# A GNN layer on one core: one tile of every fourth group gathered by column sums, and a reordered prologue

## The chip, the core and the metric

The kernel runs on one core of a Trainium2 chip. The metric is the device time of one execution in microseconds. The engines are TensorE (PE, with its weight loads as PEld), VectorE (DVE), ScalarE (ACT), GpSimd (POOL) and SyncE (SP); DMAs are issued from SP's, ACT's and POOL's queues.

## What is computed

One graph layer over 12,500 nodes with 64 features and 200,000 edges with 41 features. `dst` is sorted, `src` is random.

```python
total_edge = concatenate([x[src], x[dst], edge_feats], axis=-1)      # 200000 x 169
nbr_filter = sigmoid(bn(total_edge @ W1.T + b1, g1, bt1))            # batch norm over all edges
nbr_core   = softplus(bn(nbr_filter, g2, bt2))
agg        = segment_sum(nbr_filter * nbr_core, dst, num_segments=12500)
out        = layernorm(x + x + bn(agg, g3, bt3))
```

## The kernel before, in words

The matrix product is split: z = P[src] + Q[dst] + E W_e, with P = x W_src and Q = x W_dst + b1 made once per node. Edges are worked in 195 groups of 1,024 (two halves of 512 columns, features on partitions: half 0 on partitions 0 to 63, half 1 on 64 to 127), and one ragged rest. The program is four blocks one after the other: the prologue with the gather loop, a pass for the second norm, a pass for the segment sums, and the last norm. The change is in the first block alone.

Prologue. SP loads the index lists, weights, x in seven blocks (`x_in`) and the norms' parameters one DMA after another (lines 259 to 276), then writes the cast `dst` and the lowest `dst` of each half to DRAM and reads them back (279 to 290). For each block PE multiplies q (line 410) and p (414) in two parts each, DVE adds b1 to q (544), ACT copies p (479), and ACT's queue stores both tables (481, 483). POOL meanwhile gathers rows of x itself for the first four groups, which PE transposes and multiplies by `w_rows` (450, 453). SP enters the loop when all of q is stored and the flag is set (359 to 362).

Gather loop, with four buffers (S = 4) for most tiles. For a group g, in slot g mod 4:
- SP (`load`): waits for z of group g-4, stores the near one-hots of g-4 (303), loads the spread `dst` row for g-2 (310), the edge features (325) and two windows of 84 rows of q at an offset read into a register (330, 331).
- POOL (`gather`, line 377): waits for the index list of the group (`idx_ready`) and for z of g-4, then issues 8 indirect DMAs, each gathering 128 rows of 64 numbers of `p_table` into `rows`: 4 tiles x 2 halves.
- DVE (`group`, `near_of`): compares `dst` with the window's nodes into one-hots (584), waits for z, copies the index list of g+4 (516), takes the norm's statistics of the copied z (601), makes the near one-hots (576).
- PE (`group`): window product of one-hots and edge features (423), waits for `gathered`, then adds the four gathered tiles through the identity (456), which sets `z_ready`.
- ACT (`copy_z`): copies z from PSUM to `z_sb` (494) and issues its store to `edge_mem` (497).

From group 160 on SP also fetches 20 chunks of three groups back for the next block, one ahead of each group's loads (`fetch_ahead`), into `agg` and `s_all`, which the loop doesn't use before.

Of the kernel before, what the change touches and what calls it, by code (L numbers as in the profile page):

```python
# [17 lines left out]
P = 128  # L18
# [14 lines left out]
WIN = 84  # L33
# [3 lines left out]
PARTS_OF_BLOCK = [slice(0, 4), slice(4, PAIRS)]  # L37

# [69 lines left out]
def build(nc, xt, x_nodes, src_t, src_r, dst_t, dst_r, dst_h, dst_hr, e_main, e_ragged,  # L108
          x, w_dst, w_src, w_edges, b1, g1, bt1, g2, bt2, g3, bt3, out):
    ctx = ExitStack()  # L110
    with ctx:
# [57 lines left out]
        with stage:  # L169
# [3 lines left out]
            S = 4  # L173
# [5 lines left out]
            xg = [spare[:, s * HALF:(s + 1) * HALF] for s in range(2)]  # L179

# [51 lines left out]
            projected, q_biased = sem("projected"), sem("q_biased")  # L232
            p_projected, p_copied, p_stored = sem("p_projected"), sem("p_copied"), sem("p_stored")
# [15 lines left out]
            FETCH_AT = GROUPS // S * S - 32  # L249
# [3 lines left out]
            summed_up = sem("summed_up")  # L253

# [3 lines left out]
            def _(sp):  # L258
# [4 lines left out]
                sp.dma_start(w_rows[:], w_src).then_inc(w_in, 16)  # L263
# [5 lines left out]
                sp.dma_start(src_idx_r[:], src_r).then_inc(w_in2, 16)  # L269
                for s in range(S):  # L270
                    for h in range(2):
                        sp.dma_start(with_w[s][WIN:, h, :], w_edges).then_inc(w_in2, 16)
                sp.dma_start(with_w_all[WIN:], w_edges).then_inc(w_in2, 16)
                for n, v in enumerate((g1, bt1, g2, bt2, g3, bt3)):
                    for h in range(2):
                        sp.dma_start(gb[h * F:(h + 1) * F, n:n + 1], v.rearrange("(f a) -> f a", a=1)).then_inc(w_in2, 16)
# [15 lines left out]
                def fetch_ahead(n):  # L292

                    c = C_SLOTS + n
                    for s in range(S):
                        sp.wait_ge(z_stored[s], 16 * (-(-((c + 1) * CHUNK - s) // S)))
                    sp.dma_start(early[n] if n < EARLY else s_in[n - EARLY], chunk_of(c)).then_inc(z_ahead, 16)
# [15 lines left out]
                def load(g, s, size, general):  # L314
# [932 lines left out]
```

## Time and profile before

| | us |
|---|---|
| median of three runs | 2885.55 (2884.30 to 2888.51) |
| the profiled execution | 2888.72 |
| its span, first to last instruction | 2886.8 |

| engine | busy us (share) | instructions |
|---|---|---|
| PE | 1097.1 (38%) | 6592 |
| DVE | 958.5 (33%) | 1765 |
| ACT | 581.7 (20%) | 547 |
| POOL | 1743.4 (60%) | 1678 |

The costliest group of instructions is the indirect DMA of line 377, 1,532 on `p_table` with 1,445.1 us busy and 844.9 us idle before them. Times are microseconds from the span's start; DMA issues, register work and waits of an engine's queue are not counted as busy. "Idle before, releaser" says what ended the idle time; "issue" is time for which the profile shows no wait.

### The profile page before, as it was taken

How to read it: one execution, taken by the hardware profiler on the slowest of the kernel's cores; microseconds unless marked ns; L12 is line 12 of the kernel's file. 1: busy time of each engine (PE TensorE's matmuls, PEld its weight loads, DVE VectorE, ACT ScalarE, POOL GpSimd, SP SyncE). 2: the span in 40 equal slices, each digit the busy share in tenths (PEclk: the TensorE clock that was granted, in tenths of full speed). 3: DMA queues.
4: the chain of work that ended last, by engine and by line, in shares of the span. 5: the costliest groups of instructions: out<-in, count | busy, mean ns of one | idle time of the engine just before them, and what ended most of it. 6: DMA issues, size and time to landing. Idle time of an engine off the chain costs nothing. (4 is left out here: it accounts for less than half of the span.)

```text
span 2886.8 us, 27646 instructions
## 1 busy us (share of the span) xinstructions
PE 1097.1 (38%) x6592; PEld 665.9 (23%) x6592; DVE 958.5 (33%) x1765; ACT 581.7 (20%) x547; POOL 1743.4 (60%) x1678
## 2 busy tenths in 40 slices
PE   3332333233323333333333333333333320377777
PEld 3111112111111111111111111111111110266673
DVE  2222222121222222222222122122221249899896
ACT  1000000000000000000000000000000039799984
POOL 4566666666666666666666666666666621375764
PEclk7556555565565655555555555555655555699998
DMA  6443343333434434333334343345553329688742
GB/s 193 116 115 100 106 115 110 102 106 98 117 105 107 115 99 116 108 104 106 110 102 118 106 113 101 106 143 170 175 167 106 111 61 374 224 278 271 249 146 91
DMA packets 256468, 393.95 MB, mean 136 GB/s; under 512 B 80304, under 2 KB 132982, under 8 KB 256118
## 3 DMA queue, kind: packets, MB, share of 16 engines
q1 hardware_dynamic: 176114, 284.24, 30.6%
q0 software_dynamic: 50048, 51.30, 10.0%
q10 hardware_dynamic: 30240, 57.64, 5.4%
q8 instruction: 28, 0.46, 0.1%
q14 instruction: 38, 0.31, 0.0%
HBM read 297.82 MB, written 95.17 MB: 136 GB/s over the span
## 5 line engine op out<-in xcount | busy, mean ns | idle before, releaser
L377 POOL DMA_INDIRECT rows<-p_table,idx x1532 | 1445.1, 943 | 844.9 <-issue 499.4
L423 PE MATMUL z_ps<-into_z,with_w 128*64 128x512 f32 (+1 forms) x784 | 381.2, 1072 | 1508.1 <-issue 1027.5
L516 DVE COPY idx<-src_idx 128x8 int32 (+1 forms) x195 | 34.4, 178 | 1634.0 <-remote 1156.1
L494 ACT ACTIVATE z_sb<-z_ps 128x512 f32<-128x512 f32 x196 | 116.7, 596 | 2126.9 <-remote 1404.5
L423 PEld LDWEIGHTS z_ps<-into_z,with_w 128*64 128x64 f32 x784 | 56.3, 198 | 1565.5 <-issue 1092.7
L456 PEld LDWEIGHTS z_ps<-ident,rows 128*128 128x128 f32 x1532 | 335.4, 323 | 304.9 <-issue 304.9
L456 PE MATMUL z_ps<-ident,rows 128*128 128x128 f32 x1532 | 387.4, 432 | 0.0
L845 POOL TENSOR_TENSOR h_buf<-h_buf,s_all 128x1536 f32<-128x1536 f32 x66 | 223.4, 3423 | 91.8 <-ACT h_buf L819 91.8
L584 DVE TENSOR_TENSOR into_z<-d_in,node_ps 84x1024 f32<-84x1024 f32 x196 | 236.0, 1204 | 44.2 <-DMA d_in<-dst_f 40.0
L601 DVE BATCH_NORM_STATS2 stats<-z_sb 128x512 f32 (+1 forms) x196 | 135.7, 692 | 133.1 <-ACT z_sb L494 76.8
L856 PE MATMUL sum_ps<-near,h_rows 128*64 128x84 f32 x3128 | 152.8, 244 | 50.5 <-DVE agg L908 42.3
L856 PEld LDWEIGHTS sum_ps<-near,h_rows 128*64 128x64 f32 x3128 | 128.6, 140 | 76.2 <-issue 68.7
L916 DVE COPY h_rows<-turn_ps 128x512 f32<-128x512 f32 x196 | 129.7, 687 | 14.3 <-PE turn_ps L866 10.4
L866 PE MATMUL turn_ps<-ident,h_buf 128*128 128x128 f32 (+1 forms) x782 | 107.5, 291 | 26.3 <-POOL h_buf L845 26.3
L831 ACT ACTIVATE h_buf<-s_all,bn 128x1536 f32<-128x1536 f32 x66 | 108.1, 1638 | 0.1
L715 DVE BATCH_NORM_STATS2 stats<-s_all 128x6 f32<-128x512 f32 (+1 forms) x171 | 101.9, 676 | 0.4 <-ACT s_all L690 0.2
L866 PEld LDWEIGHTS turn_ps<-ident,h_buf 128*128 128x128 f32 (+1 forms) x782 | 90.8, 149 | 33.4 <-issue 13.9
L908 DVE TENSOR_TENSOR agg<-agg,sum_ps 64x84 f32 x392 | 93.5, 238 | 15.3 <-PE sum_ps L856 7.5
L819 ACT ACTIVATE h_buf<-h_buf 128x1536 f32<-128x1536 f32 x66 | 96.9, 1468 | 2.1
L576 DVE TENSOR_TENSOR near_one<-q_ps,rel 128x336 f32<-128x336 f32 x195 | 95.6, 490 | 0.0
L690 ACT ACTIVATE s_all<-s_all,bn 128x1536 f32<-128x1536 f32 x57 | 92.2, 1660 | 11.7 <-DMA s_all<-edge_mem 11.7
L812 ACT ACTIVATE s_all<-s_all,bn 128x1536 f32<-128x1536 f32 (+1 forms) x54 | 84.1, 1636 | 0.1
(129 smaller groups left out, 493.9 us busy)
## 6 DMA issues: line engine op xcount, KB each, us to landing
s_all<-edge_mem SPq DMA_DIRECT2D x110, 768.0 KB, 6.6
d_in<-dst_f SPq DMA_DIRECT2D x195, 336.0 KB
edge_mem<-z_sb ACTq DMA_DIRECT2D x195, 256.0 KB
into_z<-e_main SPq DMA_DIRECT2D x195, 176.0 KB
near_mem<-near_one SPq DMA_DIRECT2D x195, 168.0 KB
near<-near_mem SPq DMA_DIRECT2D x65, 504.0 KB, 4.5
rows<-p_table,idx POOLq DMA_INDIRECT x1532
with_w<-q_table SPq DMA_DIRECT2D x392, 21.0 KB
```

Source lines behind the costliest of these rows:

```text
L377: gp.indirect_dma_start(out=rows[s][0:size.tile, t, h, :], out_offset=None, in_=table, in_offset=bass.IndirectOffsetOnAxis(ap=idx[s][0:siz ...
L423: mm = pe.matmul(z_ps[s % 2][h * F:(h + 1) * F, 0:w], which(h)[0:height], into_z[s][0:height, h, 0:w], start=first, stop=False)
L456: mm = pe.matmul(z_ps[s % 2][:, t * size.tile:(t + 1) * size.tile], edges(t), eye, start=False, stop=(t == size.tiles - 1))
L494: act.activation(z_sb[s][:, 0:size.half], z_ps[s % 2][:, 0:size.half], ACT.Copy).then_inc(z_copied, 1)
L584: v.tensor_tensor(hot[s][:, :, 0:size.half], d_in[s % 2][:, :, 0:size.half], node_col[0:WIN, bass.ds(g * 2, 2)].rearrange("p (h a) -> p h ...
L601: v.bn_stats(stats[:, bass.ds(g, 1), :].rearrange("p a k -> p (a k)"), z_sb[s][:, 0:size.half]).then_inc(z_counted, 1)
L715: ins = v.bn_stats(stats[:, bass.ds(c * CHUNK + k, 1), :].rearrange("p a k -> p (a k)"), s_in[s][:, k, :])
L831: act.activation(m.cols(h_buf[m.slot % H]), m.cols(s_in[m.slot]), ACT.Exp, scale=bn2[:, 0:1], bias=bn2[:, 1:2]).then_inc(raised, 1)
L845: gp.tensor_tensor(m.cols(h_buf[m.slot % H]), m.cols(h_buf[m.slot % H]), m.cols(s_in[m.slot]), ALU.mult).then_inc(h_ready, 1)
L856: mm = pe.matmul(sum_ps[k][h * F:(h + 1) * F, 0:WIN], h_rows[m.slot % 2][0:n.tile, k, t, h * F:(h + 1) * F], hots[0:n.tile, h * n.tiles + ...
L866: mm = pe.transpose(turn_of(m, k)[0:m.size.tile, t, :], h_buf[m.slot % H][:, k, t * m.size.tile:(t + 1) * m.size.tile], ident[:])
L916: v.tensor_copy(h_rows[m.slot % 2][:, k][at], turn_of(m, k)[at]).then_inc(rows_ready, 1)
```

## The change

Column sums. For group 3 of every turn of four, in turns 3 to 42 (`HAND`), the last tile of 128 edges is no longer gathered by DMA: POOL issues 6 DMAs instead of 8. Two tables stay in SBUF for this, x transposed for half 0 (`low_table`, in `s_all`, other partitions zero) and for half 1 (`high_table`, in `agg`). A column of the tile's input is the sum of one column of each, at offsets read into registers. The 128 columns are spread over the four groups of the turn: in each, DVE makes 20 and ACT 12, into `xh`. In group 3 PE multiplies `xh` by `w_rows` into z, after both counts are there. The lists lie in DRAM in the order in which they are read; SP loads 64 numbers of them in each group.

The tables are loaded by SP in 16 pieces each while groups 4 to 11 are loaded, after p is stored. Because they occupy the buffers of the fetch-ahead, that moves from group 160 to group 175. The loops of all engines are cut into three (turns before, with and after the sums).

Prologue. PE makes all of q, then all of p, and ACT stores in that order. `w_rows`, `src_idx_r`, the norms' parameters (now one array) and the edge weights are loaded from ACT's queue in eight DMAs; they were 23 on SP's.

```diff
+SLOTS = 4
+BY_DVE, BY_ACT = 20, 12
+HAND = range(3, 43)
+PIECES = 16
...
+            low_table = s_all[:].rearrange("p s k w -> p (s k w)")[:, 0:N_PAD]
+            high_table = agg
+            hand_idx = [sb(f"hand_idx{s}", [1, 2 * P // S], I32) for s in range(S)]
+            xh = sb("xh", [P, P])
...
-            FETCH_AT = GROUPS // S * S - 32
+            FETCH_AT = HAND.stop * S + D_LAG + 1
...
@@ sync
+                def load_tables(n):
+                    if n == 0:
+                        sp.wait_ge(p_stored, 16 * BLOCKS)
+                        sp.wait_ge(places_made, 2)
+                    w = N_PAD // PIECES
+                    for table, x_t in ((low_table, x_low), (high_table, x_high)):
+                        sp.dma_start(table[:, n * w:(n + 1) * w], x_t[:, n * w:(n + 1) * w]).then_inc(tables_in, 16)
+
+                def load_hand(s, turn):
+                    part = WITH_HAND.part(s, turn)
+                    sp.wait_ge(by_dve, part)
+                    sp.wait_ge(by_act, part)
+                    sp.dma_start(hand_idx[s][:], hand_src[bass.ds(turn, 1), s]).then_inc(hand_loaded[s], 16)
...
+                    if isinstance(g, int) and S <= g < S + PIECES // 2:
+                        load_tables(2 * (g - S))
+                        load_tables(2 * (g - S) + 1)
...
+                    if hand_turn is not None:
+                        load_hand(s, hand_turn)
@@ gpsimd
-                    for t in range(size.tiles):
+                    for t in range(tiles):
@@ tensor
-                pe.wait_ge(w_in, 48)
+                pe.wait_ge(w_in, 32)
...
+                pe.wait_ge(w_in2, (4 + S) * 16)
+                for n in range(BLOCKS):
+                    for i, part in enumerate(PARTS_OF_BLOCK):
                         after(pe, p_copied, 2 * n + i - 1)
...
+                        if by_dma < size.tiles:
+                            pe.wait_ge(by_dve, turns.part(s, turn) + S)
+                            pe.wait_ge(by_act, turns.part(s, turn) + S)
+                            mm = pe.matmul(z_ps[s % 2][:, by_dma * P:], w_rows[:], xh[:], start=False, stop=True)
@@ scalar
+                def gather_by_hand(s, turn):
+                    act.wait_ge(hand_loaded[s], 16 * (turn - HAND.start + 1))
+                    act.sem_inc(bumps, 1)
+                    _, places = nc.values_load_multi_w_load_instructions(
+                        hand_idx[s][:, 2 * BY_DVE:], engines=[mybir.EngineType.Activation], min_val=0, max_val=N_NODES - 1,
+                        skip_runtime_bounds_check_because="src holds rows of x")
+                    for j in range(BY_ACT):
+                        col = s * P // S + BY_DVE + j
+                        ins = act.activation(xh[:, col:col + 1], low_table[:, bass.ds(places[2 * j], 1)], ACT.Identity,
+                                             bias=high_table[:, bass.ds(places[2 * j + 1], 1)])
+                    ins.then_inc(by_act, 1)
...
+                    if turns.by_hand:
+                        gather_by_hand(s, turn)
                     copy_z(g, s, turn, size)
@@ vector
+                def gather_by_hand(s, turn):
+                    v.wait_ge(hand_loaded[s], 16 * (turn - HAND.start + 1))
+                    v.sem_inc(bumps, 1)
+                    for first in range(0, BY_DVE, BY_DVE // 2):
+                        _, places = nc.values_load_multi_w_load_instructions(
+                            hand_idx[s][:, 2 * first:2 * first + BY_DVE], engines=[mybir.EngineType.DVE], min_val=0, max_val=N_NODES - 1,
+                            skip_runtime_bounds_check_because="src holds rows of x")
+                        for j in range(BY_DVE // 2):
+                            col = s * P // S + first + j
+                            ins = v.tensor_tensor(xh[:, col:col + 1], low_table[:, bass.ds(places[2 * j], 1)],
+                                                  high_table[:, bass.ds(places[2 * j + 1], 1)], ALU.add)
+                    ins.then_inc(by_dve, 1)
...
+                    if hand_turn is not None:
+                        gather_by_hand(s, hand_turn)
                     if more:
                         v.wait_ge(z_ready, g + 1)
                         indices(g + S, s)
```

## Rows read from the trace of the kernel before

**Rows 1.** POOL in 40 slices (tenths busy); stretches view: busy us of each engine.

```profile
POOL 4566666666666666666666666666666621375764
...
core 0: us, PE busy (x) PEld busy (x) DVE busy (x) ACT busy (x) POOL busy (x), PEclk, DMA share, GB/s
960.00:1200.00 240.00, 77.33 (x240) 40.41 (x240) 48.09 (x80) 11.94 (x20) 152.89 (x163) 0.60 0.39 109
```

**Rows 2.** Grouped lines of POOL, 240 to 1,920 us: busy, mean ns, idle, releasers.

```profile
L377 POOL DMA_INDIRECT rows<-p_table,idx x1146 | 1081.1, 943 | 603.3 <-issue 374.2 <-DVE idx L516 229.1
```

**Rows 3.** Timeline of POOL around a stop: start, duration, instruction, idle before.

```profile
1080.65 0.94 POOL L377 DMA_INDIRECT rows<-p_table,idx  x1 [0.30 <-issue]
1086.76 0.94 POOL L377 DMA_INDIRECT rows<-p_table,idx  x1 [5.17 <-DVE idx L516]
```

**Rows 4.** Timeline of DVE and PE before and at that stop.

```profile
1056.54 0.17 DVE L516 COPY idx<-src_idx 128x8 int32 x1 [4.20 <-issue]
...
1063.57 0.17 DVE L516 COPY idx<-src_idx 128x8 int32 x1 [4.20 <-issue]
...
1065.37 1.20 DVE L584 TENSOR_TENSOR into_z<-d_in,node_ps 84x1024 f32<-84x1024 f32 x1
...
1068.53 2.08 PE L456 MATMUL z_ps<-ident,rows 128*128 128x128 f32 x8
...
1085.73 0.17 DVE L516 COPY idx<-src_idx 128x8 int32 x1 [19.15 <-remote]
```

**Rows 5.** Single lines: count, ns min/median/max, first and last start.

```profile
L934 DVEq TENSOR_LOAD <-base_c x66: 530/808/840, 2504.2 to 2820.8; - x66
...
L908 DVEq FUSED_REGOPS  x392: 53/55/71, 2509.5 to 2822.7; - x196
...
L1192 DVE TENSOR_TENSOR bn<-tmp,gb x3: 159/159/161, 2359.8 to 2842.5; 128x1 f32<-128x1 f32 x3
...
L509 ACT ACTIVATE tmp<-tmp x1: 202/202/202, 2359.4 to 2359.4; 128x1 f32<-128x1 f32 x1
```

**Rows 6.** Timeline of the prologue: an indirect DMA beside a cast of DVE.

```profile
9.26 2.07 POOL L377 DMA_INDIRECT rows<-x,idx  x1 [0.30 <-issue]
9.72 1.49 DVE L523 CAST s_all<-s_all 78x2560 f32<-78x2560 int32 x1 [3.90 <-DMA dst_ri<-dst_hr]
```

**Rows 7.** Timeline of SyncE's queue, before and after the stop: two issues merged.

```profile
1066.62 7.71 SPq L331 DMA_DIRECT2D with_w<-q_table  x2
...
1086.92 1.96 SPq L331 DMA_DIRECT2D with_w<-q_table  x2
```

**Rows 8.** Grouped lines of DVE, 240 to 1,920 us: the one-hot comparison.

```profile
L584 DVE TENSOR_TENSOR into_z<-d_in,node_ps 84x1024 f32<-84x1024 f32 x144 | 174.0, 1208 | 35.0 <-DMA d_in<-dst_f 30.9 <-issue 4.1
```

**Rows 9.** The stretches view, in the stretch of the fetch-ahead.

```profile
1920.00:2160.00 240.00, 81.38 (x252) 42.59 (x252) 49.03 (x81) 11.94 (x20) 155.39 (x165) 0.58 0.59 175
```

**Rows 10.** Timeline of the prologue, all engines.

```profile
46.60 0.94 POOL L377 DMA_INDIRECT rows<-x,idx  x1 [0.30 <-issue]
52.15 0.56 DVE L544 TENSOR_TENSOR agg<-q_ps,b_all 128x384 f32<-128x384 f32 x1 [28.99 <-remote]
...
60.05 1.06 PE L410 MATMUL q_ps<-w_q,agg 128*128 128x128 f32 x8
...
64.27 0.69 DVE L544 TENSOR_TENSOR agg<-q_ps,b_all 128x512 f32<-128x512 f32 x1 [1.01 <-PE q_ps L410]
...
67.40 0.69 DVE L544 TENSOR_TENSOR agg<-q_ps,b_all 128x512 f32<-128x512 f32 x1 [1.01 <-PE q_ps L410]
...
74.73 0.76 SPq L310 DMA_DIRECT2D d_in<-dst_f  x2
...
81.98 1.98 PE L423 MATMUL z_ps<-into_z,with_w 128*64 128x512 f32 x4 [12.38 <-DMA with_w<-q_table]
...
88.86 0.94 POOL L377 DMA_INDIRECT rows<-p_table,idx  x1 [41.32 <-DVE idx L516]
```

More of the change, by code:

```diff
@@ L253, in build, with __init__, tiles_by_dma, gathered @@
             summed_up = sem("summed_up")
+            class Turns:
+                def __init__(self, first, stop, by_hand, before):
+                    self.first, self.stop, self.by_hand, self.before = first, stop, by_hand, before
+                def tiles_by_dma(self, s, size=FULL):
+                    return size.tiles - (1 if self.by_hand and s == S - 1 else 0)
+                def gathered(self, s, turn, size=FULL):
+                    done = self.before[s] + (turn - self.first) * 2 * self.tiles_by_dma(s)
+                    return 16 * (done + 2 * self.tiles_by_dma(s, size))
+                def part(self, s, turn):
+                    return (turn - self.first) * S + s + 1
+            def following(first, stop, by_hand, turns=None):
+                before = [0] * S
+                if turns:
+                    before = [turns.before[s] + (turns.stop - turns.first) * 2 * turns.tiles_by_dma(s) for s in range(S)]
+                return Turns(first, stop, by_hand, before)
+            EARLIER = following(0, HAND.start, False)
+            WITH_HAND = following(HAND.start, HAND.stop, True, EARLIER)
+            LATER = following(HAND.stop, R_TURN, False, WITH_HAND)
+            HAND_DONE = (len(HAND) + 1) * S
+            def all_turns(eng, body, stop=R_TURN):
+                for s in range(S):
+                    body(s, s, 0, EARLIER)
+                for turns in (EARLIER, WITH_HAND, LATER):
+                    if turns.by_hand:
+                        eng.wait_ge(tables_in, 2 * PIECES * 16)
+                    with eng.Fori(max(turns.first, 1), min(turns.stop, stop)) as i:
+                        for s in range(S):
+                            body(i * S + s, s, i, turns)
             blk = stage.enter_context(nc.Block())
@@ L369, in _, with gather @@
             def _(gp):
-                def gather(g, s, size, table):
+                def gather(g, s, size, table, tiles):
                     gp.wait_ge(idx_ready, g + 1)
@@ L424, in window, with group @@
                     return mm
-                def group(g, s, turn, size, general):
+                def group(g, s, turn, turns, size, general):
                     w = size.half
@@ L441, in group @@
                             window(s, w, lambda h: with_w_all, WIN, False).then_inc(win_used, 1)
-                    pe.wait_ge(gathered[s], turn * 2 * TILES * 16 + 2 * size.tiles * 16)
+                    pe.wait_ge(gathered[s], turns.gathered(s, turn, size))
                     def edges(t):
@@ L1224 @@
     w_dst = np.zeros((2, F, 2, F), w1.dtype)
-    w_edges = np.zeros((E_ROWS, F), w1.dtype)
-    w_edges[:EDGE_F] = w1[:, 2 * F:].T
+    w_edges = np.zeros((E_ROWS, 2, F), w1.dtype)
+    w_edges[:EDGE_F] = w1[:, 2 * F:].T[:, None]
+    norms = np.stack([np.concatenate([a["L0_gnn_" + k]] * 2) for k in ("g1", "bt1", "g2", "bt2", "g3", "bt3")], axis=1)
     for h in range(2):
```

101 lines of the change are left out of this document (56 added, 45 removed).

## The prediction

> **What bounds the kernel now.** I read the page's slices first, to cut the run into stages, and then the busy time of each engine in one even stretch of the long first stage, the gather loop over 195 groups. Of 240 us GpSimd (POOL) is busy 153, PE 77, VectorE (DVE) 48, ScalarE (ACT) 12; the DMA engines stand at 0.39 [rows 1]. The slices show POOL at five to six tenths from the third to the 32nd of 40 [rows 1]: the loop fills four fifths of the span, and the change touches nothing behind it.
>
> Next the grouped lines of POOL alone, over a stretch in which the loop runs evenly, 240 to 1,920 us. There 1,146 indirect DMAs were issued [rows 2]. 1,680 us / 1,146 = 1.466 us for each, so 11.73 us for a group of eight. Of the 1.466 us, 0.943 are the instruction and 0.53 are idle: 374.2 us "issue", 229.1 us in waiting for the copy of the index list [rows 2].
>
> The timeline shows what these two are. Within a run POOL is busy 0.94 us and idle 0.30 for each DMA [rows 3]; with rounding a pitch of 1.247 us. So eight cost 9.98 us, and this is fixed cost per instruction. Then it stops: after the DMA that ends at 1081.59 the next begins at 1086.76, released by the index copy, which may only come when PE has summed the group four back [rows 3]. That copy waited 19.15 us for "remote" and came 4.1 us after POOL had stopped, though PE's row for that group starts at 1068.53; the two copies before it are 7.03 us apart [rows 4]. I can't name the mechanism, but the pattern is clear: the ring of DVE, PE and ACT needs 7.0 us for a group when rows are there, POOL needs 9.98, and stalls add (11.73 - 9.98) = 1.75 us. POOL's number of DMAs is the term to shorten; DVE, ACT and PE have spare time.
>
> **The change, part by part.**
>
> (1) 80 gathers fewer. In turns 3 to 42, group 3 of each turn of four gathers three tiles instead of four: 2 DMAs x 40 turns = 80. If only their issue goes: 80 x 1.244 us (0.943 + 0.30) = 99.5 us. If the stalls shrink in proportion: 80 x 1.466 = 117.3 us. I take 99.5, since a stall follows the end of a run, not the DMA. A turn is then 30 DMAs, 37.3 us, or 9.3 us for a group.
>
> (2) Column sums on DVE. In 160 groups DVE gets, between the one-hot comparison of a group and its next index copy, two register loads of 20 values and 20 additions of a column, each with two register addresses. Nearest rows: a load of six values takes 0.81 us and one of two 0.53 [rows 5], so 0.07 us a value and 1.79 us for 20 (an estimate from these rows; flat would be 0.81). An addition of 128x1 is 0.159 us and a register operation 0.055 [rows 5]. A column costs between 0.1 us, if these overlap as on L908, and 0.159 + 2 x 0.055 = 0.27 us in series. I take 0.2. In the ring, the comparison starts 1.80 us after the index copy and takes 1.20 [rows 4], so sums begin at 3.0 us. With the first load hidden: 3.0 + 1.79 + 20 x 0.2 = 8.8 us to the next copy; from below 3.0 + 0.81 + 2 = 5.8; from above, nothing hidden, 3.0 + 3.58 + 5.4 = 12.0. At 8.8 it is over the ring's 7.0 but under POOL's 9.3, and where the copy waits for POOL's stop anyway it is free. I charge 12 us for catching up more slowly after stalls; bounds 0 and the case of rival B. If the cover goes (no stalls, POOL quicker), each group costs 8.8 instead of 7.0 us.
>
> (3) Column sums on ACT. One load of 24 values, 0.53 + 22 x 0.07 = 2.1 us, and 12 activations of 128x1 at 0.202 us [rows 5] = 2.4, perhaps 3.7 with their register work. ACT is busy 12 us for 20 groups, 0.6 us of a group's 11.7 [rows 1], and sits in front of the same wait. Queued behind are only its own copy and store. It is done before PE is, in 7.0 us, so it costs nothing; without that cover, 5.8 us a group.
>
> (4) PE. One multiplication replaces four passes of the same tile; nothing. In group 3 of a turn it waits for DVE and ACT of that same group. The sums end about 8.8 us after the previous copy, PE without them is done at 7.0; 40 x 1.8 = 72 us if no stall covered it. It is inside the 12 us above; 72 stays as an upper bound.
>
> (5) Port. The additions read both operands from SBUF. A row shows that DVE can hold POOL up: an indirect DMA beside a 1.49 us cast took 2.07 instead of 0.94 us [rows 6]. DVE's loop work today, with one SBUF operand each, leaves the mean at 0.943 [rows 2]. Bounds: 0 and one addition on each of 1,200 DMAs, 0.159 x 1,200 = 191 us. I take 5, nearer the loop's own rows.
>
> (6) SyncE's queue. Each of 160 groups gains two waits and one index load between the dst row load and the edge load. Both waits are for sums four groups back, long done. But in POOL's long runs this queue creeps: the same pair of table loads takes 7.71 us beside a run and 1.96 just after it [rows 7]. DVE waited 30.9 us in 144 groups for these loads [rows 8]. Bounds 0 and as much again, 34; I take 6.
>
> (7) Tables: 32 transfers, 2 x 128 x 12,544 x 4 bytes = 12.8 MB, go out from SyncE's queue in groups 4 to 11, ahead of loads that the loop needs. The present fetch-ahead, 15.7 MB in 20 groups, left the pace as it was: 20 activations on ACT in 240 us, as in the other stretch, at a DMA share of 0.59 instead of 0.39 [rows 1, 9]. 12.8 MB in 8 groups would add about 0.4, to 0.8. Bounds 0 and, all of it exposed at that stretch's 175 GB/s [rows 9], 73 us; I take 8, near the end that this stretch stands for. The fetch-ahead moves to the last 20 groups and is still issued four groups before its data are waited for: nothing; uncovered, one transfer of 0.79 MB at 175 GB/s, 4.5 us.
>
> (8) Prologue. 23 small DMAs leave SyncE's queue, eight go to ACT's. But the queue does not hold the prologue: DVE sits until 52.15 before its next q block, while POOL issues its x gathers up to 47.5 us [rows 10]. After that, blocks of q and p together come every 3.13 us (64.27, 67.40), SyncE starts the loop at 74.73, PE its first group at 81.98, POOL at 88.86 [rows 10]. Eight of a block's 14 passes take PE 1.06 us [rows 10], so q alone is 1.86 us a block, five blocks 9.3 instead of 15.7: SyncE starts 6 us earlier. All of p now comes after q, 7 x 1.86 = 13 us, from about 63 to 76, and the first group waits for it: it starts near 77, 5 us earlier. Bounds -9 and +3; I take -5.
>
> Sum: -99.5 + 12 + 5 + 6 + 8 - 5 = -73.5 us. The profiled execution took 2,888.7 us (span 2,886.8); 2,888.7 - 73.5 = 2,815.2. It lies 3.2 above the median of the runs, so the forecast is **2,812 us**. Best case, every bound from below: -117.3 - 9, 2,760.
>
> **Rivals.**
>
> A. The stalls grow by what the gathers lose. The copy comes only after POOL has stopped [rows 4]; if that cycle, not the DMAs, sets the pace, stalls go from 1.75 to 2.4 us a group and nothing is saved. For: releases follow the stop by 3 to 4 us. Against: the runs between stops are POOL's own time. Time: 2,885.6 - 5 + 8 = 2,888.
>
> B (other side). DVE becomes the bound. Place: the queue between comparison and index copy; behind it wait POOL, bn_stats and the store. Price: with both loads in series and c us a column, 3.0 + 3.58 + 20c. It decides from 11.73, so from c = 0.26. At 0.30 a group takes 12.58, (12.58 - 11.73) x 160 = +136, 3,022 us. For: 0.27 is the upper bound in (2), no row has a load of 20 or an address from two registers in this loop, and SyncE's queue creeps beside POOL. Against: DVE's own rows keep their length in the stretch in which that queue creeps [rows 4].
>
> C. The port. 0.08 us more for each of 1,200 DMAs is +96: 2,812 - 5 + 96 = 2,903. It decides from about 78/1,200 = 0.065 us.
>
> **How the numbers follow.** Forecast 0.70, between 2,760 and 2,875. A 0.08, of which 0.06 ends within 0.2% and 0.02 below. B 0.15, C 0.07, both slower. About 0.2% (5.8 us) is what a measurement of this kernel tells from no change. Faster 0.72, same 0.06, slower 0.22. Below 2,760 I leave 0.04; the upper end must take in C and the near part of B, 2,940, with 0.1 above.
>
> **What would show it.** Right: 1,452 indirect DMAs on p_table, still 0.94 us each, and a turn of about 44 us between 300 and 2,000 us; DVE's additions in 5 to 6 us a group; POOL's waits still on the index copy, about 1.7 us a group. Step 2 is wrong if DVE's index copy starts right behind the last sum in most groups; 5, if POOL's mean rises above 0.97; 6, if DVE waits much over 31 us for dst rows; 7, if groups 8 to 15 are slower than the rest; 8, if POOL's first p gather is not near 84. The forecast as a whole fails if POOL is no longer the one that runs without pause between stops.

## The result and the profile after

The change makes the kernel slower: 3,037.7 us in the median of the runs (3,028.8 to 3,046.0) against 2,884.9 for the kernel before beside it (2,879.9 to 2,888.5), a ratio of 1.053 with a 95% interval of 1.051 to 1.055. The forecast was 2,812 us. The profiled execution took 3,036.3 us, its span 3,034.2.

Where the time came from can be read from ScalarE's copies of z, one for each group. The table gives when the copy of a group starts in the two profiled executions, and the us per group between them.

| | before | after |
|---|---|---|
| copy of group 4 | 131.6 | 122.9 |
| copy of group 12 | 220.1 | 218.4 |
| copy of group 172 | 2,107.0 | 2,254.9 |
| copy of group 195 (the last) | 2,355.7 | 2,502.3 |
| us a group, 12 to 172 (column sums after) | 11.79 | 12.73 |
| us a group, 172 to 195 | 10.81 | 10.75 |
| from the last copy to the end | 531.1 | 532.0 |

The prologue is 8.7 us shorter at group 4, and the loop with the sums is 149.6 us longer: nearly all of the loss lies there. POOL, which should have had less to do, has longer stops. First the row of slices of the page after, then the grouped lines of 300 to 1,920 us (columns: busy us, mean ns of one; idle us before, with releasers).

```profile
POOL 4565555555555555555555555555566641177674
...
L442 POOL DMA_INDIRECT rows<-p_table,idx x957 | 904.5, 945 | 716.1 <-DVE idx L617 443.0 <-issue 273.1
L691 DVE TENSOR_TENSOR xh<-s_all,agg 128x1 f32 x2544 | 370.0, 161 | 808.5 <-issue 803.9
L591 ACT ACTIVATE xh<-s_all,agg 128x1 f32 x1533 | 315.1, 282 | 515.7 <-issue 515.5
L699 DVE TENSOR_TENSOR into_z<-d_in,node_ps 84x1024 f32<-84x1024 f32 x127 | 153.9, 1212 | 73.7 <-issue 51.4 <-DMA d_in<-dst_f 22.1
L617 DVE COPY idx<-src_idx 128x8 int32 x127 | 24.7, 194 | 37.9 <-issue 21.3 <-PE z_ps L529 8.8 <-remote 0.8
```

POOL's indirect DMA is as long as before, 945 ns against 943 [rows 2]. What grew is its idle time behind the index copy: 443.0 us in 1,620 against 229.1 in 1,680 [rows 2]. Of DVE's new line only 370 us are additions; 803.9 us are idle time that ends with "issue": nothing the profile shows was waited for. A column costs (370.0 + 808.5) / 2,544 = 0.46 us with its share of the register loads. Before all its other instructions together DVE is idle for only 131.4 of the 1,620 us. So DVE's own chain has become as long as a group: in the mean of 124 groups the comparison starts 1.99 us after the index copy and takes 1.21, and from its end to the next index copy, with the sums between, it is 9.54 us. That makes 12.74 us, and a group takes 12.73. The timeline around one stop shows how (start, duration, instruction, idle before).

```profile
1021.09 0.16 DVE L691 TENSOR_TENSOR xh<-s_all,agg 128x1 f32 x1 [3.04 <-issue]
1022.07 0.94 POOL L442 DMA_INDIRECT rows<-p_table,idx  x1 [0.30 <-issue]
1022.49 0.16 DVE L691 TENSOR_TENSOR xh<-s_all,agg 128x1 f32 x1 [1.24 <-issue]
1023.32 0.94 POOL L442 DMA_INDIRECT rows<-p_table,idx  x1 [0.30 <-issue]
1023.89 0.16 DVE L691 TENSOR_TENSOR xh<-s_all,agg 128x1 f32 x1 [1.24 <-issue]
1024.56 0.94 POOL L442 DMA_INDIRECT rows<-p_table,idx  x1 [0.30 <-issue]
1025.29 0.16 DVE L691 TENSOR_TENSOR xh<-s_all,agg 128x1 f32 x1 [1.24 <-issue]
1026.68 0.16 DVE L691 TENSOR_TENSOR xh<-s_all,agg 128x1 f32 x1 [1.24 <-issue]
...
1030.16 1.43 DVE L691 TENSOR_TENSOR xh<-s_all,agg 128x1 f32 x10 [1.42 <-issue]
1031.66 0.17 DVE L617 COPY idx<-src_idx 128x8 int32 x1
1032.69 0.94 POOL L442 DMA_INDIRECT rows<-p_table,idx  x1 [7.18 <-DVE idx L617]
```

Here, while POOL issues its gathers, and for some 2 us after its last one (1,024.56 + 0.94), one column comes every 1.40 us. Once that is over, ten columns take 1.43 us, 0.143 each. The index copy comes 0.07 us behind the last sum, and POOL, which stood still for 7.18 us, goes on a microsecond later. In the kernel before the same copy ended a stop of 5.17 us [rows 3]. An engine's sequencer is the part that works through its queue: register work, register loads, waits, semaphore increments, issues. Its own row for the column addresses says the same (ns: shortest, median, longest; 300 to 1,920 us):

```profile
L691 DVEq FUSED_REGOPS  x2540: 4/69/1398, 300.0 to 1918.9; - x196
```

An address takes 69 ns in the median and up to 1,398, that is, twice 0.70. Below, "slow" is an instruction of a sequencer that takes over 0.6 us. Most aren't: between 300 and 1,900 us 299 of 2,508 addresses are slow, 288 of them at about 0.70 us. When they are slow goes by the age of POOL's run. Of all of DVE's sequencer instructions in that stretch, register loads aside, 42 of 1,576 are slow in the first 8 us of a run of gathers, 379 of 488 later in it, 97 of 131 in the 2.5 us after its last gather, and none of 1,221 after that.

### The profile page after: what moved, and what is told of

It is laid out like the page before. It is cut to its first block and busy times, and to the rows that moved or that the text cites. A ratio compares the mean times of both kernels' runs of the same rounds, so it can differ in the third digit from the quotient of the medians.

```text
span 3034.2 us, 39694 instructions
## 1 busy us (share of the span) xinstructions
PE 1117.1 (37%) x6592; PEld 675.0 (22%) x6592; DVE 1427.8 (47%) x4965; ACT 975.8 (32%) x2467; POOL 1670.5 (55%) x1598
## 5 line engine op out<-in xcount | busy, mean ns | idle before, releaser
L442 POOL DMA_INDIRECT rows<-p_table,idx x1452 | 1372.2, 945 | 1064.5 <-DVE idx L617 632.6
L691 DVE TENSOR_TENSOR xh<-s_all,agg 128x1 f32 x3200 | 465.0, 160 | 1000.4 <-issue 994.7
L591 ACT ACTIVATE xh<-s_all,agg 128x1 f32 x1920 | 394.7, 282 | 645.2 <-issue 644.8
L525 PEld LDWEIGHTS z_ps<-ident,rows 128*128 128x128 f32 (+1 forms) x1452 | 319.1, 323 | 306.3 <-issue 306.3
L525 PE MATMUL z_ps<-ident,rows 128*128 128x128 f32 (+1 forms) x1452 | 371.2, 434 | 0.0
```

What stands on the lines that cost most here:

```text
L442: gp.indirect_dma_start(out=rows[s][0:size.tile, t, h, :], out_offset=None, in_=table, in_offset=bass.IndirectOffsetOnAxis(ap=idx[s][0:siz ...
L525: mm = pe.matmul(z_ps[s % 2][:, t * size.tile:(t + 1) * size.tile], edges(t), eye, start=False, stop=(t == size.tiles - 1))
L591: ins = act.activation(xh[:, col:col + 1], low_table[:, bass.ds(places[2 * j], 1)], ACT.Identity, bias=high_table[:, bass.ds(places[2 * j ...
L691: ins = v.tensor_tensor(xh[:, col:col + 1], low_table[:, bass.ds(places[2 * j], 1)], high_table[:, bass.ds(places[2 * j + 1], 1)], ALU.add)
```

## The experiments

Theories. 1: while POOL issues indirect DMAs back to back, every instruction that a sequencer handles on DVE, ACT or SyncE takes about 0.70 us or a multiple, so that the number of instructions is what the sums cost. 2: the sums' reads and engine work (rival C's port among them). 3: SyncE's queue. 4: tables and prologue. 5: register loads and addresses as such. 1b, formed later: slowness is a backlog, since gathers come faster than something behind them drains. Each ratio is to the kernel before, run beside the experiment on the same chip. Chips differ: the kernel before takes 2,884 to 2,885 us on most, but 2,909 beside four of the runs below and 2,901 beside two, so ratios are compared rather than times. The us a group are those between the copies of group 12 and 172.

**Without the sums.**

```diff
-  places = values_load_multi(hand_idx[s] ...)
-  for j in range(...): ins = tensor_tensor / activation (xh[:, col] ...)
-  ins.then_inc(by_dve / by_act, 1)
+  sem_inc(by_dve / by_act, 1)
```

> The changed kernel without its register loads and column sums on VectorE and ScalarE (the last tile of every fourth group is then multiplied from zeros); tables, index lists, semaphores and the 80 gathers fewer stay. In the trace after, the loop with sums runs at 12.73 us a group against 11.79 before. Theory 1 (each instruction that a sequencer handles takes about 0.70 us while GpSimd runs indirect DMAs back to back, and the sums are some 90 such instructions a group): what is left is 30 DMAs a turn at 1.247 us and the old stalls, 9.35 + 1.75 = 11.1 us a group, so 3,037 - 160 x 1.6 = 2,780 us (2,760 to 2,810). Theory 2 (the sums' data path: reads of SBUF, the engines' work) says the same here. Theory 3 (SyncE's queue with the index lists in it) and theory 4 (tables and prologue) say that most of the loss stays: above 2,960.

Measured: 2,792.4 us, ratio 0.969 (0.967 to 0.971), 11.19 us a group. Tables, index lists and prologue don't hold the loss by themselves: 3 and 4 fall as its whole cause. The 80 gathers fewer, with tables and lists in place, are worth 84 us against the prologue alone (2,876.6 us, below), of the 99.5 that step 1 of the prediction gave them. The sums cost the other 245 us (3,037.7 to 2,792.4).

**Other instructions in place of the sums,** in the kernel before:

```diff
   # between the comparison and the index copy, groups 12 to 171
+  for _ in range(40):
+      v.sem_inc(bumps, 1)
```

> The kernel before with 40 semaphore increments added on VectorE in each of groups 12 to 171, between the comparison and the index copy: no data, no register, no table. Theory 1: at up to 0.70 us each beside GpSimd's runs they hold the index copy back as the sums do, 3,000 to 3,130 us. Theory 2 (data path) and theory 5 (register loads and column addresses): 40 x 0.03 us, the length of such an instruction on this engine when nothing disturbs it, = 1.2 us a group under cover, so 2,885 to 2,900.

Measured: 3,060.9 us, ratio 1.062 (1.060 to 1.063), 12.87 us a group. The row of these increments, 300 to 1,900 us:

```profile
L599 DVEq EVENT_SEMAPHORE  x4997: 2/21/1409, 300.6 to 1899.9; - x200
```

Increments that read no data, load no register and compute no address are stretched to 1.409 us, 672 of these 4,997 are slow, and they cost 176 us, more than the whole change (153). So theory 2 isn't needed for the loss, and theory 5 falls as the reason: neither a load nor an address is in these instructions.

**The same sums on fixed columns.**

```diff
-  places = values_load_multi(hand_idx[s] ...)
-  ... low_table[:, bass.ds(places[2 * j], 1)], high_table[:, bass.ds(places[2 * j + 1], 1)]
+  ... low_table[:, 300 * j:300 * j + 1], high_table[:, 300 * j + 7:300 * j + 8]
```

> The changed kernel with the same 20 additions and 12 activations a group, but on fixed columns: no register loads and no column addresses (the sums are then of the wrong columns). A column is one sequencer instruction instead of two. Theory 1: a slow column costs 0.70 us instead of 1.40, and the loads go; some 2,830 to 2,930 us. Theory 2 (reads and engine work, which are unchanged): 3,020 to 3,040. Theory 5 (register loads and addresses as such): all of the loss goes, about 2,780 as in the run without sums.

Measured: 2,821.2 us, ratio 0.978 (0.976 to 0.980), 11.40 us a group: 9 us better than theory 1 had it at best, 41 above theory 5, and far from theory 2, with as many additions and activations and the same number of bytes read. With that theory 2 falls. So 216 of the 245 us between the changed kernel and the one without sums go with the loads and addresses, which are instructions of the sequencer alone. Theory 1's count of 0.70 us for each instruction is not borne out: the late columns of this run have one instruction each, and still come 1.40 us apart (259 of 2,802 intervals) more often than 0.70 (169).

**The prologue alone.**

```diff
-  WITH_HAND = following(HAND.start, HAND.stop, True, EARLIER)
+  WITH_HAND = following(HAND.start, HAND.stop, False, EARLIER)
   # no table or list loads; SyncE's loop and FETCH_AT as before
```

> The kernel before with the new prologue alone: parameters on ScalarE's queue, dst table made first. In the trace after, the fourth group's copy came 8.7 us earlier than before. All theories but 4: 2,885 - 8.7 = 2,876 us (2,872 to 2,882). Theory 4 (the loss is in what the prologue leaves behind): 2,885 or more.

Measured: 2,876.6 us, ratio 0.998 (0.996 to 0.999), 11.71 us a group: 8 us, as expected.

**SyncE's queue made shorter.** SyncE's instructions are slow in the kernel before already, so its stops might be SyncE's. Three runs: the loop written out; with it the new prologue and one unchecked register load for a turn; the same on the changed kernel.

```diff
-  with sp.Fori(1, FETCH_AT // S) as i:
-      for s in range(S):
-          load(i * S + s, s, FULL, general)
-  for g in range(FETCH_AT, GROUPS):
+  for g in range(S, GROUPS):
       load(g, g % S, FULL, general)
```

> The kernel before with SyncE's loop over the groups written out: addresses and wait values are constants, so SyncE handles some 16 instructions a group instead of 24.7. Nothing else is touched. In the trace before, the last 23 groups have this form already and run at 10.81 us a group against 11.79 in the loop. Theory 1 in its wider form (the stalls of the kernel before are SyncE's instructions at 0.70 us beside GpSimd's runs, which hold back the loads of the q windows): 160 x 0.98 = 157 us less, 2,728 us (2,710 to 2,760). Rival (the stalls are the way from GpSimd's stop over PE and the index copy, whatever SyncE does): 2,875 to 2,890.

> The kernel before with the new prologue, SyncE's loop written out, and the eight window starts of a turn loaded by one register load without the range check: some 11 instructions of SyncE a group. Theory 1: stalls shrink further, between GpSimd's 9.98 and 10.81 us a group; 2,885 - 9 - 160 x 1.5 = 2,636 us (2,590 to 2,710). If 10.81 is already the floor of something else: 2,720.

> The changed kernel, sums and tables in it, with the same short SyncE queue. Theory 1: VectorE's 46 and ScalarE's 26 instructions a group for the sums are still slow beside GpSimd's runs and set the pace; 12.0 to 12.7 us a group, 2,920 to 3,030 us. Rival (SyncE's queue is what suffers, and the sums only add to it): as short as the run with the short queue alone less 80 gathers, some 2,560.

Measured: 2,880.5 us, ratio 0.999 (0.997 to 1.001); 2,861.5, ratio 0.992 (0.991 to 0.994), of which the prologue is 8 us; 2,947.0, ratio 1.022 (1.020 to 1.024). The wide form of theory 1 fell: with a third, then more than half of SyncE's instructions gone, POOL only runs longer before it stops: 24 gathers and then a stop of 5.0 us in the second kernel, where the kernel before mostly has 16 and 3.2. The mean from gather to gather hardly moves, 1.453 us against 1.468. With the sums in, the short queue is worth 91 us, and the time is what theory 1 had for it; so the instructions of the other queues count there too. In the second kernel's trace, around such a stop:

```profile
1046.68 2.08 PE L529 MATMUL z_ps<-ident,rows 128*128 128x128 f32 x8
...
1055.60 0.94 POOL L446 DMA_INDIRECT rows<-p_table,idx  x1 [0.30 <-issue]
1060.85 0.17 DVE L621 COPY idx<-src_idx 128x8 int32 x1 [16.12 <-remote]
1060.88 0.60 ACT L581 ACTIVATE z_sb<-z_ps 128x512 f32<-128x512 f32 x1 [18.52 <-remote]
...
1061.88 0.94 POOL L446 DMA_INDIRECT rows<-p_table,idx  x1 [5.34 <-DVE idx L621]
```

PE's last multiplications of a group are over by 1,048.8, as the profile models them, but DVE and ACT, both waiting for just that, see it only at 1,060.8, 4.3 us after POOL's last DMA ended. The trace's record of that semaphore's update stands at 1,060.70. So the two don't look late; the update comes late. Whether the multiplications really ended at 1,048.8 can't be seen, since their ends are modelled. Before the change it was the same: PE's row at 1,068.53 and a copy at 1,085.73 with "remote" [rows 4]. The prediction took this as a pattern without a name.

**POOL slowed down.** If a backlog does all this, a pause before each gather should help.

```diff
   # ahead of each gather of groups 12 to 171
+  gp.wait_ge(paused, pauses[0] + 1)
+  gp.memset(pause[:], 0.0).then_inc(paused, 1)
+  pauses[0] += 1
   # POOL's loop over these groups is written out for it
```

> The changed kernel with GpSimd slowed down in groups 12 to 171: a memset of 128x128 (0.20 us in the prologue's rows) ahead of each gather, so about 1.45 us or more from one to the next instead of 1.247. Theory 1b (instructions get slow because the indirect DMAs come faster than something behind them drains, so that a backlog grows along a run: slowness begins 7 to 11 us into a run and outlasts it by 2 to 3): the slow instructions go, a group takes 7.5 x 1.5 = 11.2 us and little more, and the slower GpSimd gives a faster kernel, 2,790 to 2,920 us. Rival (each indirect DMA slows them at any pace): 12.73 plus 7.5 x 0.25, over 14 us a group, 3,200 to 3,400 us.

> The changed kernel, paced more: a memset of 128x390 ahead of each gather of groups 12 to 171. The memset of 128x128 gave a pitch of 1.336 us (0.95 + 0.23 + 0.16), stops of 4.35 us instead of 6.69, and 930 slow instructions on VectorE still; this one should give 1.6. Theory 1b (backlog, drained at about 1.45 us for a gather): slow instructions on VectorE nearly gone, stops nearly gone, 7.5 x 1.62 = 12.2 us a group and little more, 2,945 to 2,990 us. Rival (slow beside any gather): 930 slow instructions as before, 12.23 + 7.5 x 0.27 = 14.2 us, 3,270 us.

> The changed kernel paced with a memset of 128x250, between the two measured: 128x128 gave a pitch of 1.336 us and stops, 128x390 gave 1.555 us, no stop and no slow increment, address or wait on VectorE. By these rows 128x250 gives 0.95 + 0.16 + 0.33 = 1.44 us. Theory 1b with a drain below 1.44 us a gather: no stops, 7.5 x 1.44 = 10.8 us a group in place of 11.66, about 2,730 us where the kernel before takes 2,885. With a drain above it: stops and slow instructions are back, 11.3 us a group or more, above 2,810.

> The same with a memset of 128x290, pitch 0.95 + 0.16 + 0.363 = 1.475 us. Theory 1b with a drain of 1.45 to 1.47 us (the mean per gather of the kernels before, which stop): no stops, 11.1 us a group, about 2,775 us. If the slow instructions only go near 1.555: 11.5 us a group and more, above 2,840.

Measured, with the pause's width: 128, 2,952.4 us, ratio 1.024 (1.022 to 1.026); 250, 2,811.3 (2,786 to 2,826), ratio 0.977 (0.973 to 0.981); 290, 2,763.7, ratio 0.958 (0.956 to 0.960); 390, 2,869.1, ratio 0.987 (0.985 to 0.989), where the kernel before took 2,909 beside it. Width 128 missed theory 1b's range (2,790 to 2,920) but lies far below its rival's; 390 came out below its range, since nothing is added to 7.5 x 1.555 = 11.66 us a group; 250 fell on the side where the stops come back; 290 is near the forecast of 2,775. All four have POOL's loop written out, and 128 still stops, so that isn't what ends the stops. POOL's lines (300 to 1,900 us) for widths 128, 250 and 290, one fence each:

```profile
L448 POOL DMA_INDIRECT rows<-p_table,idx x983 | 935.2, 951 | 182.7 <-issue 182.7
L446 POOL MEMSET pause<- 128x128 f32 x982 | 221.0, 225 | 269.2 <-DVE idx L629 268.8 <-issue 0.4
```

```profile
L448 POOL DMA_INDIRECT rows<-p_table,idx x1074 | 1025.5, 955 | 182.8 <-issue 182.3 <-DVE idx L629 0.5
L446 POOL MEMSET pause<- 128x250 f32 x1074 | 355.4, 331 | 46.9 <-DVE idx L629 45.6 <-issue 1.3
```

```profile
L448 POOL DMA_INDIRECT rows<-p_table,idx x1088 | 1035.3, 952 | 178.4 <-issue 178.2 <-DVE idx L629 0.2
L446 POOL MEMSET pause<- 128x290 f32 x1088 | 395.3, 363 | 0.1
```

The waiting for the index copy goes from 268.8 us to 45.6 to 0.2. And the column addresses of DVE, for width 390:

```profile
L703 DVEq FUSED_REGOPS  x2750: 69/69/81, 300.5 to 1899.8; - x197
```

No address is slow any more: 81 ns at most, where the changed kernel has 1,398. With width 290 a group takes 10.98 us, POOL's 7.5 x 1.471 = 11.03 and nothing else. This version beats both kernels: 4.2% less than before, 9.0% less than after, with each gather issued later.

**The kernel before, paced, and SyncE short and paced.**

```diff
   # new prologue; pause of 128x290 (first), 128x250 (second), 128x128 (third)
```

> The kernel before with the new prologue (2,877 us) paced with the 128x290 memset in groups 12 to 171: no sums, eight gathers a group. Theory 1b: its stops (3.2 us after 16 gathers) were the backlog too, so they and SyncE's slow instructions go, and the pace is what it was, 8 x 1.475 = 11.8 us a group: 2,865 to 2,895 us with POOL at an even pitch. Rival (its stops have another cause): the pause comes on top, 8 x (1.475 + 0.2) = 13.4 us a group, 3,140 us.

> The paced kernel with the 128x250 memset and SyncE's queue short and written out. If SyncE's instructions are part of what backs up, this one runs without stops where the same pace with the long queue has them, 10.8 us a group, about 2,730; if the gathers alone are, as the one without, within 10 us.

> The kernel with the new prologue and the short SyncE queue (2,861 us) with the pause of 128x128 in groups 12 to 171, so a pitch of 1.336 us. There, runs of 24 gathers and stops of 5.0 us gave 1.453 us a gather on average. Theory 1b in its strict form (1.45 us a gather is the drain, however it is spread): unchanged, 2,850 to 2,870. If a slower pace spares more of the backlog than it costs: down to 160 x 8 x (1.453 - 1.36) = 119 us less, 2,740.

Measured: 2,879.2 us, ratio 0.998 (0.997 to 1.000); 2,795.1, ratio 0.970 (0.967 to 0.972); 2,874.9, ratio 0.988 (0.987 to 0.990). The first is the sharpest: with a pitch of 1.475 us the stops of the kernel before are gone, and the time is what it was. SyncE's register operation at its table loads, first in the kernel before, then in this one (300 to 1,900 us):

```profile
L331 SPq FUSED_REGOPS  x273: 2/43/1393, 300.9 to 1898.5; - x137
```

```profile
L393 SPq FUSED_REGOPS  x272: 37/43/43, 301.7 to 1897.6; - x136
```

Of 1,250 such operations of SyncE in that stretch none is slow; in the kernel before it was 288 of 1,263. So the old stops, the 1.75 us a group that the prediction carried along, behave as a backlog paid in a lump, as theory 1b has it. The second stands at 0.970 where the long queue at the same pace gave 0.977, some 16 us more, with intervals that lie just apart (up to 0.9719, from 0.9725), and it still stops (25 times against 29): SyncE's instructions add a little there. It missed both of its forecasts. The third is 0.4% better than the short queue without a pause (0.992): a pause too short for the backlog to go is worth little.

**Less of TensorE's work, and fewer rows,** each on the kernel before with the new prologue:

```diff
-  for t in range(4): mm = pe.matmul(z_ps[... tile t], edges(t), eye, ...)
+  mm = pe.matmul(z_ps[s % 2][:, 0:w], w_rows[:], xg[s % 2][:, 0:w], ...)
```

```diff
-  gp.indirect_dma_start(out=rows[s][0:128, t, h, :], ... idx[s][0:128, j:j + 1])
+  gp.indirect_dma_start(out=rows[s][0:64, t, h, :], ... idx[s][0:64, j:j + 1])
```

> The kernel before with the new prologue (alone 2,877 us), and in groups 12 to 171 the four multiplications by the identity replaced by one over 512 columns of an old tile: TensorE gets 12 instructions less of some 28 a group, the same columns; gathers and all waits stay (the gathered rows of these groups then don't enter the sum). In the trace of the kernel with the short SyncE queue, TensorE's group at 1,046.7 to 1,048.8 us is only seen by VectorE and ScalarE at 1,060.7, 12 us later and 4.1 after GpSimd's stop; the group before 2.1 us late, the one before that 0.1. Theory 1c (TensorE's own instructions are held up in the same way, and that delay, not SyncE, makes the stalls): with 12 of 28 gone a group takes between 10.0 and 11.2 instead of 11.71 us, 2,600 to 2,795 us. Rival (stalls go with the gathers, 0.2 us each, whatever TensorE does): 2,868 to 2,885.

> The kernel before with the new prologue (2,877 us), and in groups 12 to 171 each indirect DMA gathers 64 rows instead of 128 (the other rows of these groups stay old). As many gathers, half the rows. If what backs up is rows: no slow instructions on SyncE, hardly a stop, and the pace falls to GpSimd's (at most 9.98 us a group) or the 7.0 us ring of VectorE and TensorE: 2,590 us or less. If it is indirect DMAs as such: 11.7 us a group, 2,870 to 2,885.

Measured: 3,045.4 us, ratio 1.049 (1.045 to 1.051), and 2,925.6, ratio 1.005 (1.004 to 1.007). The first missed both of its numbers, on the slow side; the second came nearer to "indirect DMAs as such". With 12 instructions fewer on TensorE POOL mostly runs 32 gathers, all four slots, and then stops for 8.35 us on average; 1.585 us from gather to gather instead of 1.466. That the longer run is what makes the longer stop is argued from the rows, not shown by itself. Half the rows leave SyncE's slow operations where they were (305 of 1,229): it isn't rows or bytes that back up. But by the traces a gather stays 32 packets, 16 of data (2,048 bytes with 128 rows, 1,024 with 64) and 16 of 4 bytes, so this run doesn't part the gather from its packets. With the shorter instruction (0.903 us, a pitch of 1.207) the stops are longer, 4.9 us.

**One engine's sums at a time.**

```diff
-  # the other engine's loads and sums
+  sem_inc(by_dve / by_act, 1)
```

> The changed kernel without VectorE's loads and sums; ScalarE's load of 24 values and its 12 sums a group stay (the other 20 columns are zeros). Without any sums it took 2,792 us. If ScalarE's share is free, as the prediction's step 3 has it: 2,785 to 2,805. If its instructions are slow enough to hold back the copy of z in which TensorE, VectorE and the store wait: 2,850 to 2,950.

> The changed kernel without ScalarE's load and sums; VectorE's 20 sums a group stay. If the whole loss is VectorE's queue ahead of the index copy: 3,015 to 3,040, as the changed kernel. If the two engines share it: 2,900 to 3,000, and the two losses against the run without sums (2,792) add up to 245 us or less.

Measured: ScalarE alone 2,848.1 us, ratio 0.982 (0.980 to 0.984); VectorE alone 3,008.6, ratio 1.036 (1.033 to 1.039). Against the run without sums (0.969) that is 1.3% and 6.7%, some 37 and 194 us of the 2,884.5; both together lost 8.4%. VectorE's queue carries most of it, ScalarE's is not free. Put on 2,884.5 us, ScalarE alone is 2,832, between its two forecasts, and VectorE alone 2,989, in the range of a shared loss.

The gathers of eleven of these kernels in one table, from their starts between 300 and 1,900 us (pitch: median from start to start within a run; a stop is a pause at least 0.9 us longer):

| kernel | pitch | stops | mean us of one | us from gather to gather |
|---|---|---|---|---|
| half the rows | 1.207 | 64 | 4.91 | 1.504 |
| before | 1.249 | 74 | 3.15 | 1.468 |
| short SyncE queue | 1.249 | 45 | 4.98 | 1.453 |
| after without sums | 1.249 | 78 | 3.17 | 1.491 |
| after | 1.250 | 63 | 6.60 | 1.693 |
| after, pause 128 | 1.336 | 65 | 4.40 | 1.630 |
| short SyncE queue, pause 128 | 1.344 | 35 | 3.74 | 1.464 |
| after, pause 250 | 1.442 | 29 | 1.69 | 1.491 |
| after, pause 290 | 1.471 | 0 | | 1.471 |
| before with new prologue, pause 290 | 1.475 | 0 | | 1.475 |
| after, pause 390 | 1.555 | 0 | | 1.555 |

Whatever is done at pitches below, no kernel gets under 1.45 us from gather to gather over the whole stretch; from 1.471 on there are no stops. (The last 23 groups, without pause in any kernel, run at 10.6 to 11.0 us, 1.33 to 1.37 a gather, in all kernels but the three without stops, where they take 11.3 to 12.0; that SyncE's written-out loop there is the reason was the guess behind the written-out kernel, and it fell. This stays open.) What is it that drains at this rate? Not settled. It isn't the gathers' data: by the packets in the trace, the last packet of a gather ends 2.15 us after the gather's start in the median of the kernel before, and 2.1 at the end of a run, where the backlog should be longest. DVE, ACT and SyncE show slow instructions, semaphores from PE come late, and instructions of other queues add to it: at about 1.47 us SyncE has 241 slow register operations of 1,547 with the sums and none of 1,250 without. All times here are of recorded executions, so whether the records of the instructions are among what backs up can't be told from these runs; in the slow stretches the starts and the lengths of instructions mostly come in steps of about 0.70 us. The Trainium skill says in NOTIFIC — the notification-queue block, section Overflow: three behaviours, one of which stalls the engine, that this block holds its producers up rather than lose a record inside. Instructions held up on several engines would look like that, but no run here tests it.

## Why the prediction was wrong, step by step

**Step 1 (80 gathers fewer) held.** 11.71 us a group with the new prologue alone, 11.19 without sums: 160 x 0.52 = 83 us, somewhat under the 99.5 taken.

**Step 2 (VectorE's sums) failed, in the price of a column and with it in the cover.** It took c = 0.2 us a column, 0.27 at most, 8.8 us from copy to copy under POOL's 9.3, and charged 12 us. The sums of both engines cost 245 us, VectorE's alone some 194. Undisturbed, a column is 0.143 us, better than c; late in POOL's run it is 1.40, five times the upper bound, and 0.46 on average with the loads. DVE's chain from copy to copy is 12.74 us, so it isn't under POOL's time but sets it. The prediction's own sign for this step came true: the index copy starts within 0.2 us of the last sum in 91 of 124 groups. The loads weren't the error: a load of ten columns takes 1.37 us in the median where nothing disturbs it (width 390), and 1.79 had been taken. The bounds came from rows of register work in a stretch where POOL issues no gathers (the rows of 2,504 us and later [rows 5]; the last gather starts at 2,336.6), put into one where it issues them without pause.

**Two rows in hand pointed different ways.** The prediction read SyncE's table loads at 7.71 us beside a run and 1.96 after it [rows 7], called it a queue that creeps, and used it for SyncE alone. Against DVE doing the same it held that "DVE's own rows keep their length in the stretch in which that queue creeps" [rows 4]. Those rows are two big engine instructions, not the sequencer's. But DVE's sequencer was quick there as well; its register operation at the index copy (300 to 1,900 us):

```profile
L516 DVEq FUSED_REGOPS  x136: 75/75/75, 306.1 to 1895.1; - x136
```

Over 8 us into a run of gathers, 529 of SyncE's 873 sequencer instructions are slow in the kernel before (loads aside), and none of DVE's 174. DVE had 6 of them a group and SyncE 25; the change gave DVE 29, and 40 increments did the same to it. So the row of SyncE was the warning, and DVE's own rows couldn't show the price of many in a row. That it takes many in a row is argued from these counts; no run varied the number. The additions kept their length too (161 ns); what stretched was what stands between them.

**Step 3 (ScalarE at nothing) failed** by 37 us, and ScalarE's register operations are slow beside the run too (232 of 1,696); step 4 (PE) shows nothing of size, but no run had it alone.

**Step 5 (port) held.** 945 ns against 943, so rival C, with a chance of 0.07, is out.
**Step 6 (SyncE's queue) is open in size.** DVE waits 22.1 us for dst rows, less than the 30.9 before [rows 8], so its sign of failure didn't come. But with the sums in, a shorter queue is worth 91 us, without them 15 (2,876.6 to 2,861.5). By the traces the change added some five instructions a group to this queue (24.9 to 29.6) and the short queue takes away over ten, so 91 is no measure of what the change added. Without the sums the five are there as well, and the stops are as long as before (3.17 us against 3.15); by themselves they cost little.

**Step 7 (tables) cost nothing:** the copy of group 12 starts at 218.4 us after, at 220.0 without sums, both with tables, and at 219.5 with the prologue alone, without them. **Step 8 (prologue)** gave 8 us instead of 5; POOL's first p gather came at 81.4, against 88.86 [rows 10].

**The rivals.** B came true: DVE is the bound, at its place (the queue between comparison and index copy), past its point (c = 0.26; by its formula 12.73 us a group is c = 0.31) and nearly at its price (3,022 at c = 0.30; 3,038 measured). That the price is so near is partly luck: by their records the two loads take 2.4 us a group, not 3.58, and a column without them some 0.36. B had 0.15. What was wrong is the reason for so low a chance. A fell as it stands, since the gathers saved are worth 84 us without the sums. That a stop's length isn't independent of what POOL does was its true core: the stops are the price of POOL's own pace, as the paced kernel before shows. With it the claim of the first part falls, that 9.98 us a group are fixed and 1.75 a separate loss: between 300 and 1,900 us a gather cost about 1.45 to 1.47 us either way.

Per group the sum closes. Before: 9.98 + 1.75 = 11.73 from rows, 11.79 measured. After: 7.5 x 1.250 = 9.38, and 63 stops of 6.60 us in 1,600 us, 126 groups of 12.73, are 3.31 a group: 12.69. POOL got 0.6 us a group back and lost 1.6.

## What to carry to other kernels

Before you add many small instructions to an engine, look for any queue in the trace whose register operations or waits come in steps far above their median, and see what runs beside them; a price measured elsewhere in the kernel doesn't hold there, and an engine that has only a few of them a group proves little for many. Where one engine issues back to back and then stops in a rhythm, try it slower: here a pause that made the pitch as long as the mean cost 3 us (2,876.6 to 2,879.2) and gave SyncE's queue its speed back, and DVE's, nearly everywhere, in the changed kernel (width 290: 12 slow register operations of 3,633). Only then was the change worth anything: 3,038 us without the pause, 2,764 with it.

## What the runs showed of the hardware

- Beside indirect DMAs issued every 1.25 us, some instructions of the sequencers of DVE, ACT and SyncE take 0.70 us or 1.40 where they otherwise take 0.02 to 0.07: after the change 439 of DVE's 3,103 register operations, 232 of ACT's 1,696 and 309 of SyncE's 1,317, before it 288 of SyncE's 1,263 and none on DVE and ACT. Those of PE and POOL never did. At a pitch of 1.475 us and eight gathers a group none did in the kernel before. Rows per gather (64 or 128, both 32 packets) hardly made a difference.
- A multiplication of PE that the profile has end at 1,048.8 us was seen by DVE and ACT 12 us later in such a stretch, at 1,060.8.
- The gathers' own packets are not late there: the last one ends 2.15 us after the gather's start in the median.
- A memset of 128x128 ahead of each gather takes 0.225 us and lengthens the pitch by only 0.087 (1.250 to 1.336), since half of the 0.30 us between two gathers goes.
- The pause has a price on DVE: beside memsets of 128x290 the index copy of the kernel before takes 647 ns in the median, where it took 172. It was under cover there.
